# A mixture-of-experts tile pipeline: two runs of two units joined into one run of four

## What was changed

All four units become one run, so the drain and the fill between units 1 and 2 are gone. Tiles are gathered four ahead everywhere, except there: in the last four steps of unit 1 nothing of unit 2 is gathered but its tile 0, in the last step, and steps 0, 1 and 2 of unit 2 gather two tiles each (1 and 2, 3 and 4, 5 and 6). The functions on TensorE and ScalarE keep their text and follow RUNS.

```diff
-G_FIRST = 2
-
-RUNS = [(0, 1), (2, 3)]
+LATE = 2
+CATCH_UP = 3
+
+RUNS = [(0, 1, 2, 3)]
...
-            def begin(u, ahead):
+            def wait_lists(u):
                 pool.wait_ge(s_rows, u + 1)
                 pool.wait_ge(s_xn_st[u], 16 * QUARTERS)
-                for d in ahead:
-                    gather(Tile(u, 0), d)
 
             for u in range(UNITS):
                 if begins_run(u):
-                    if u == 0:
-                        begin(u, range(G_FIRST))
-                    for d in range(G_FIRST, G_AHEAD):
+                    wait_lists(u)
+                    for d in range(G_AHEAD):
                         gather(Tile(u, 0), d)
 
+                def ahead(t):
+                    unit, j = t.at()
+                    if unit == LATE and j < CATCH_UP:
+                        return (j + 1, j + 2)
+                    if unit == LATE - 1 and j + G_AHEAD >= TILES:
+                        return (1,) if j == TILES - 1 else ()
+                    return (G_AHEAD,)
+
                 def step(t, mid):
-                    if t.has(G_AHEAD):
-                        if t.at(G_AHEAD) == (u + 1, 0):
-                            pool.wait_ge(s_rows, u + 2)
-                            pool.wait_ge(s_xn_st[u + 1], 16 * QUARTERS)
-                        gather(t, G_AHEAD)
-                    if t.s == t.last + 1 and u + 1 < UNITS:
-                        begin(u + 1, range(G_FIRST))
+                    for d in ahead(t):
+                        if t.has(d):
+                            if t.at(d)[1] == 0:
+                                wait_lists(u + 1)
+                            gather(t, d)
                     if t.has(-2):
                         scatter(t, -2)
                 tile_steps(u, step, plan(u))
```

## The computation

```python
x = x + conv_gate(ln_c(x))                    # both images share one batch norm
t = to_tokens(x)                              # 4096 tokens of 128 channels an image
t = t + moe0(ln_t(t))                         # units 0 and 1: 8 experts, 2 chosen a token
x = from_tokens(t)
x = x + mix(ln_c(x))                          # per image: sum of max pools by a score
t = to_tokens(x)
t = t + moe1(ln_t(t))                         # units 2 and 3

def moe(xf):                                  # one unit
    sel_w, sel_idx = top_k(softmax(xf @ Wr.T + br), 2)
    h = gelu(xf @ W1[e] + b1[e])              # 128 -> 512
    y = h @ W2[e] + b2[e]                     # 512 -> 128
    return sum of sel_w * y over the two chosen experts
```

## Baseline

| what | before |
|---|---|
| median of 3 runs (lowest to highest) | 1140.71 us (1138.15 to 1145.29) |
| the profiled execution, its time | 1127.53 us |
| the profiled execution, its span | 1125.8 us |
| PE (TensorE matmul) busy | 827.4 us (73%) |
| PEld (weight load) busy | 696.9 us (62%) |
| DVE (VectorE) busy | 565.2 us (50%) |
| ACT (ScalarE) busy | 523.3 us (46%) |
| POOL (GpSimd) busy | 623.6 us (55%) |
| stretch 600 to 620 us: PE busy, granted clock, DMA share | 18.90 us, 1.00, 0.88 |
| stretch 620 to 640 us: PE busy, granted clock, DMA share | 5.39 us, 0.72, 0.67 |
| stretch 640 to 660 us: PE busy, granted clock, DMA share | 18.54 us, 0.94, 0.65 |

### Its profile

The page is one execution under the profiler, slowest core; times in us unless marked ns, Lnnn a source line. Parts: engine busy times, 40 slices in busy tenths (PEclk is TensorE's granted clock), DMA queues, the critical chain, the costliest instruction groups (busy, mean ns, idle before and its releaser), DMA issues.

```text
span 1125.8 us, 14750 instructions
## 1 busy us (share of the span) xinstructions
PE 827.4 (73%) x4305; PEld 696.9 (62%) x4305; DVE 565.2 (50%) x1308; ACT 523.3 (46%) x1427; POOL 623.6 (55%) x598
## 2 busy tenths in 40 slices
PE   1855388887868777977879488777998876877780
PEld 0434277765768666756769377666887755655680
DVE  8957912370500191899967296999581004100005
ACT  1405055552445444544467256444394533444463
POOL 1000165676566675488753654888566666665641
PEclk9875589898988987899989798989699888897885
DMA  8001353443556662344347743533258545545456
GB/s 316 1 0 56 102 174 114 136 153 99 176 148 205 220 225 94 103 131 130 105 127 247 258 129 103 154 119 121 68 159 255 178 155 192 167 145 187 136 143 224
DMA packets 55391, 167.63 MB, mean 149 GB/s; under 512 B 13888, under 2 KB 13901, under 8 KB 55056
## 3 DMA queue, kind: packets, MB, share of 16 engines
q1 hardware_dynamic: 36880, 130.98, 34.9%
q0 software_dynamic: 18432, 35.70, 11.0%
HBM read 137.26 MB, written 31.46 MB: 150 GB/s over the span
## 4 chain that ended last, share of the span: by engine, by line
PE 46%; issue 12%; ACT 10%; DVE 9%; another core or an unknown queue 8%; POOL 8%; DMA 6%; SPq 1%; POOLq 0%; ACTq 0%; DVEq 0%
PE h_ps L770 17%; PE yT_ps L783 16%; POOL xg L500 4%; POOL y_rows L509 4%; PE turn_ps L705 3%; PE acc_ps L722 3%; DMA xg<-xn_rows,tile_rows 3%; ACT hT L583 3%; DVE tok L1239 2%; PE xT_ps L759 2%; PE yr_ps L793 2%; ACT work L621 2%; ACT yT L594 1%; PE h_ps L873 1%
## 5 line engine op out<-in xcount | busy, mean ns | idle before, releaser
L509 POOL DMA_INDIRECT y_rows<-yr,tile_rows x288 | 313.2, 1088 | 262.1 <-ACT yr L603 188.5
L500 POOL DMA_INDIRECT xg<-xn_rows,tile_rows x288 | 306.2, 1063 | 216.3 <-DVEq L1205 128.8
L770 PE MATMUL h_ps<-xT,expert 128*128 128x256 f32 (+1 forms) x1408 | 328.9, 384 | 68.0 <-issue 31.8
L583 ACT ACTIVATE hT<-h_ps,expert 128x256 f32<-128x256 f32 (+1 forms) x704 | 255.6, 448 | 164.4 <-PE h_ps L770 83.6
L783 PE MATMUL yT_ps<-hT,expert 128*128 128x256 f32 (+1 forms) x1408 | 307.5, 370 | 26.6 <-ACT yT L594 24.2
L770 PEld LDWEIGHTS h_ps<-xT,expert 128*128 128x128 f32 x1408 | 253.6, 217 | 106.0 <-issue 66.0
L783 PEld LDWEIGHTS yT_ps<-hT,expert 128*128 128x128 f32 x1408 | 255.0, 213 | 62.1 <-ACT yT L594 30.1
L1239 DVE SCALAR_TENSOR_TENSOR tok<-work,share,tok 128x128 f32<-128x128 f32 x224 | 61.1, 346 | 345.7 <-DMA work<-y_rows 313.6
L594 ACT ACTIVATE yT<-yT_ps,expert 128x256 f32<-128x256 f32 (+1 forms) x176 | 73.8, 440 | 165.0 <-PE yT_ps L783 103.3
L571 ACT ACTIVATE xT<-xT_ps 128x256 f32<-128x256 f32 x144 | 56.0, 389 | 138.5 <-PE xT_ps L759 86.7
L759 PE MATMUL xT_ps<-ident,xg 128*128 128x128 f32 x288 | 61.9, 299 | 72.8 <-DMA xg<-xn_rows,tile_rows 66.6
(11 more groups left out here) (210 smaller groups left out, 640.1 us busy)
## 6 DMA issues: line engine op xcount, KB each, us to landing
expert<-in_experts SPq DMA_DIRECT2D x176, 514.5 KB
work<-y_rows SPq DMA_DIRECT2D x24, 512.0 KB, 9.5
xn_rows<-work SPq DMA_DIRECT2D x16, 512.0 KB, 2.6
xg<-xn_rows,tile_rows POOLq DMA_INDIRECT x288
y_rows<-yr,tile_rows POOLq DMA_INDIRECT x288
tok<-in_x_tokens SPq DMA_DIRECT2D x8, 512.0 KB, 7.1
state<-in_x SPq DMA_DIRECT2D x2, 2048.0 KB, 17.3
work<-y_rows SPq DMA_DIRECT2D x16, 256.0 KB, 5.7
```

Source lines behind the costliest of these rows:

```text
L500: pool.indirect_dma_start(xg[:, s, h, :], None, xn_rows[unit], bass.IndirectOffsetOnAxis(ap=tile_rows[unit % 2][:, at, 0, h:h + 1], axis=0)) \
L509: pool.indirect_dma_start(y_rows[unit], bass.IndirectOffsetOnAxis(ap=tile_rows[unit % 2][:, at, 1, h:h + 1], axis=0), yr[:, s, h, :], None ...
L583: ins = act.activation(hT[:, s, c, cols], h_ps[c // 2][:, c % 2, cols], func, bias=expert[:, t.load(h) % W_RING, BIAS + c:BIAS + c + 1])
L770: mm = pe.matmul(h_ps[c // 2][:, c % 2, cols], expert[:, t.load(h) % W_RING, c * P:(c + 1) * P], xT[:, t.slot(2), cols], start=True, stop= ...
```

## Forecast, written ahead of the run

The order of small steps on GpSimd, TensorE and unit 1's last store bounds the border, not throughput. Outputs 21 to 25 us later, up to 8.6 absorbed, leave 12 to 25, likeliest 17: 1158 us, range 1147 to 1168.

## Timing with the edit

New time over old: 1.0122, so slower.

The change makes the kernel slower: 1152.10 us median (1150.64 to 1154.93, 4 runs) against 1139.43 us (1136.41 to 1145.29, 4 runs), a ratio of 1.0122 with a 95% interval of 1.0073 to 1.0171.

A forecast was written before the change was run, and what follows sets the result against it.

The forecast's parts named there:

- the ring: Border of units 1 and 2: gathers, TensorE steps and scatters follow each other, so the last scatter is issued at 652 to 656 us, was 631.
- the first delayed tile's rows: Unit 2's tile 0: gather issue 2.6 us, landing 3 to 5, TensorE 4.5, copy 1, done at 628 to 630 us.
- up to 8.6 us would be absorbed: Behind the border, where VectorE waited for ScalarE before: up to 8.6 us of the outputs' 21 to 25 us delay may vanish.
- The sum: Whole kernel: delay left after absorption, 12 to 25 us, likeliest 17.
- one path: Unit 1's outputs load 21 to 25 us later, VectorE combines and normalises later, steps 4 to 7 of unit 2 shift.
- the TensorE gaps that the old border would lose: Drain between units 1 and 2: its price before was two TensorE gaps, one of 7.3 us shown; the change removes the drain.
- The way to the other side: Border: rows land sooner, outputs' delay hides behind ScalarE, only removed TensorE gaps count, 1133 us; no chance of its own given.

## Looking back

### Why the forecast had the right direction, and what it missed

The main cause of the measured outcome: joining the units puts TensorE's turn of unit 2's tile 0, and then of its tile 1, ahead of the matmuls of unit 1's last tiles. Each of those turns waits for a gather that GpSimd could only just issue, and the next scatter and gather wait for the matmuls behind the turn. In the trace unit 1's outputs are asked for 22.0 us later by it, and the channel means of the mix come 13.9 us later. With these two turns alone moved to the end of their steps, on TensorE and ScalarE, the loss of 1.22% (0.73 to 1.71) fell to 0.30% (between a gain of 0.12 and a loss of 0.72); nothing else of the change was undone.

Point by point:

- The forecast laid the ring out in time: copy of the first delayed tile's rows at 628 to 630 us, the next at 642 to 646, the last scatter issued at 652 to 656, and the outputs of unit 1 loaded 21 to 25 us later. Brought to the same start (the after-execution was 4.9 us behind when VectorE read unit 2's row list), the scatters began at 628.8 and 642.9, the last issue ended at 652.9, and the load came 22.0 us later. These times held, the first of them with some luck: the rows landed in 1.5 us where 3 to 5 were set down, TensorE took 6.3 us where 4.5 were, behind a gap and at a granted clock of 0.63, and the copy and the start of the scatter 1.7 where 1 was. The errors cancelled.
- It said that up to 8.6 us would be absorbed where VectorE had waited for ScalarE. That wait went from 8.57 to 1.54 us, and the whole stretch from the read of the row list to the mix's channel means grew by 13.9 us, from 73.96 to 87.88, for the 22.0 us of delay: 8.1 us were absorbed, 7.0 of them in that wait. This held too.
- The sum was set at 17 us, near the middle of 12 to 25. The medians differ by 12.7 us, the low end. The term that was mis-sized is what remains after absorption: 17 of some 23 us of delay lets 6 be absorbed, and 8.1 of 22.0 were, which leaves 13.9 us in the stretch.
- The mechanism was told as one path, that what is behind shifts because unit 1's outputs are late. As the path that ends last in the trace of the changed kernel it is right: TensorE waited 7.1 us for VectorE's normalised tokens there, and with only the output load put two steps later in the kernel before, the loss was 1.11% (0.60 to 1.62). As the only carrier it does not stand. With the outputs replaced by data already on the core, so that they can't be late, the joined border still cost 1.45% (0.97 to 1.93) against the old border with the same replacement. With the two turns moved as well that kernel came down from 1.43% to 0.39% over the kernel before. So the same two turns also delay the stream of tiles itself, a path that the forecast did not have. It named the TensorE gaps that the old border would lose and put no price on those that the new border makes: three of 7.9, 8.0 and 4.1 us where there were two of 7.3 and 6.1.
- The way to the other side (the outputs' delay hides, only removed gaps count, 1133 us) had no removed gaps to count. Even with both turns moved back and no outputs waited for, the joined kernel took 1.0039 (0.9996 to 1.0082) of the kernel before: no gain was measured from leaving out the drain. In single traces the stretch to the channel means was 6.3 us shorter than in the old border with the same replacement (71.5 against 77.8 us), and it did not show in the medians.

What stays open: how the two paths add, and whether the stream alone would have cost as much in the changed kernel. In that kernel the stream reached unit 2's mix only 4.7 us later than before (47.9 instead of 43.2 us behind the read of the list, its wait for VectorE left out), while the joined kernels with late outputs ruled out lagged more: 54.9 us with unit 0's outputs loaded in place of unit 1's, and 53.3 us with none loaded, against 46.1 for the old border with none. In those VectorE works beside the border instead of behind it, and in the second one of GpSimd's scatters took 2.83 us instead of 1.0, so the stream's lag of the change by itself was not isolated. The traces of the two kernels without outputs show 6.8 of the 13.7 us between their medians from the read of the list to the channel means; where the rest lies is not shown.

### What to carry to other kernels

A software pipeline that runs across a border puts the first work of the next part ahead of the last work of this one; if that first work waits for something just asked for, an in-order engine holds back work that was ready, and the results behind it. Where a lookahead has to be cut at a border, move the consumer back in the engine's order together with the producer, or keep the drain. And an experiment that takes away one late path tells whether that path is needed: here the loss stayed when the late outputs were taken away (1.45%), and only moving what delayed both paths brought it down. Such an edit can also burden the path that is left, as VectorE's earlier work did here, so it needs a base with the same edit, and even then it does not give that path's size in the kernel itself.

### What the runs showed of the hardware

Some of GpSimd's indirect DMAs take longer to issue beside VectorE's work. In the changed kernel VectorE did nothing from 640 to 660 us, and all scatters and gathers in that stretch took 0.94 to 1.01 us. From 664.3 to 681.7 us it combined (scalar_tensor_tensor on two inputs in the core's memory, 0.35 us each), and two of the issues took over 2 us:

```profile
673.87 2.19 POOL L510 DMA_INDIRECT y_rows<-yr,tile_rows  x1 [5.32 <-ACT yr L607]
...
677.79 2.59 POOL L501 DMA_INDIRECT xg<-xn_rows,tile_rows  x1 [0.30 <-issue]
```

In the joined kernel that loaded unit 0's outputs in place of unit 1's, without a wait, VectorE combined from 636.6 to 654.0, and GpSimd's timeline has, among others of about 1 us:

```profile
646.27 2.06 POOL L501 DMA_INDIRECT xg<-xn_rows,tile_rows  x1 [0.30 <-issue]
648.64 1.10 POOL L501 DMA_INDIRECT xg<-xn_rows,tile_rows  x1 [0.31 <-issue]
650.04 2.56 POOL L501 DMA_INDIRECT xg<-xn_rows,tile_rows  x1 [0.30 <-issue]
```

The kernels with no outputs loaded show the same: one scatter of 2.83 us in the joined kernel, two of 2.64 and 2.57 us in the old one. Over the whole trace of the kernel before, 14 of the 576 indirect DMAs took over 1.6 us to issue. All 14 lay beside a VectorE instruction with two tensor inputs (227 issues did); none of the 304 beside an idle VectorE and none of the 45 beside its other instructions took so long. The changed kernel has 15 of 221, 0 of 312 and 0 of 43. The Trainium skill, page "SBUF — State Buffer", section "SBUF: two separate sides", says that VectorE and GpSimd share a pair of ports that one of them holds for a whole instruction. It names VectorE's two-port modes, and its instructions with two inputs in that memory against a GpSimd operation that reads it. The rows agree in kind with the second case, as these DMAs take their row lists (tile_rows) from that memory; that the port is the reason is not shown, as no run here took it by itself.

A gather's row ends before its data are there. In the changed kernel the last issue for tile 0 ended at 624.2 us and TensorE began at 625.75, 1.5 us later, and for tile 1 GpSimd's row ended at 638.6 and TensorE began at 640.2, while before it was 5.2 us from the end of the second issue (623.2) to the turn. What made it longer there is not shown; the DMA share was 0.74 from 620.9 to 628.4 us before, and 0.62 from 621.9 to 625.75 us in the changed kernel. The Trainium skill, page "Perfetto Trace Analysis", section "DMA Instruction — SWDGE (GPSIMD)", says that such a row ends when the descriptors are written and not when the data have moved; the trace agrees with these 1.5 to 5.2 us.

After a gap TensorE is slow for a while: the 16 matmuls of 128 x 128 that take 1.95 us in the stream took 3.62 us right after the 7.94 us gap. The granted clock was 0.50 from 626.2 to 629.6 us, where these matmuls ran, and 1.00 over 600 to 620 us. The windows of the changed kernel, with the busy time of PE, PEld, DVE, ACT and POOL, the clock, the DMA share and GB/s:

```profile
600.00:620.00 20.00, 17.80 (x149) 16.74 (x147) 14.17 (x30) 13.32 (x46) 7.84 (x7) 1.00 0.77 268
620.00:640.00 20.00, 6.43 (x36) 6.20 (x36) 1.64 (x4) 3.57 (x12) 8.21 (x9) 0.68 0.41 126
640.00:660.00 20.00, 15.76 (x70) 13.40 (x71) 0.00 (x0) 8.87 (x22) 10.43 (x11) 0.81 0.26 76
660.00:680.00 20.00, 14.55 (x67) 12.04 (x66) 15.52 (x58) 9.02 (x23) 12.00 (x10) 0.83 0.89 329
```

Behind the three gaps of the changed kernel the first group of matmuls (L774) took 3.62, 3.57 and 3.43 us, where such groups take 1.95 or, in the form 128 x 256, 1.89 in the stream. So each gap cost its own length and 1.5 to 1.7 us more in that group, and some tenths in the group after it (2.32 us instead of 1.95 behind the first).
